# The softmax denominator on VectorE, and two sets of buffers in the output stage

### What is the reference?

```python
x = x + layernorm(rwkv_attention(layernorm(x)))        # a scan over the tokens
x = x + layernorm(ffn_stack(layernorm(x)))             # two layers:
#   h = shift_token(x); q, k, v = split(h @ wqkv); l2norm, rotary
#   o = local attention: windows of 512 queries over the last 1024 keys, masked
#       attn = softmax(sim); out = attn @ v
#   x = x + o @ wo;  h = layernorm(shift_token(x)) @ w1 -> a * gelu(g) -> @ w2
```

### What was edited?

In the attention the sum of the two partial denominators moves from GpSimd to VectorE, and the reciprocal, formed as exp(-ln(s)) on ScalarE, becomes VectorE's reciprocal instruction:

```diff
-                    p.add("g", vn1, inc=True, waits=[st_ex[it]])
-                    t_g1 = p.tok("g")
-                    def vr1(e, s1c=s1c):
-                        return e.activation(s1c, s1c, AF.Ln)
-                    p.add("s", vr1, waits=[t_g1])
-                    def vr2(e, s1c=s1c):
-                        return e.activation(s1c, s1c, AF.Exp, scale=-1.0)
-                    p.add("s", vr2, inc=True)
-                    t_rc = p.tok("s")
+                    p.add("v", vn1, waits=[st_ex[it]])
+                    def vn2(e, s1c=s1c):
+                        return e.reciprocal(s1c, s1c)
+                    p.add("v", vn2)
...
-                    p.add("v", vn3, waits=[t_rc])
+                    p.add("v", vn3)
```

```diff
-        with nc.sbuf_tensor("XO", [128, CH, FT], BF16) as XO, \
-             nc.sbuf_tensor("XOF", [128, CH, FT], F32) as XOF, \
+        with nc.sbuf_tensor("X2", [128, 2, CH, FT], BF16) as X2, \
+             nc.sbuf_tensor("XF2", [128, 2, CH, FT], F32) as XF2, \
...
+                par = fb % 2
+                XO = X2[:, par]
+                XOF = XF2[:, par]
...
-                if fb > 0:
-                    w_lx.append(prev_vgate)
+                if vgate_par[par] is not None:
+                    w_lx.append(vgate_par[par])
...
-                t_lx = p.dma("y", "xo", XO[:], xsp_h[:, :, col:col + FT],
-                             waits=w_lx)
+                t_lx = p.dma("y", f"xo{par}", XO[:],
+                             xsp_h[:, :, col:col + FT], waits=w_lx)
...
                                  waits=wly + [t_lx])
...
-                        if c == 0 and last_pe_tok is not None:
-                            w.append(last_pe_tok)
+                        if c == 0 and tp_par[par] is not None:
+                            w.append(tp_par[par])
```

More of the change, by code:

```diff
@@ L1616, in build @@
                 l, t_prev_writes, t_front, t_gate_prev)
-        with nc.sbuf_tensor("XO", [128, CH, FT], BF16) as XO, \
-             nc.sbuf_tensor("XOF", [128, CH, FT], F32) as XOF, \
-             nc.sbuf_tensor("YF4", [128, CH, FT], BF16) as YF4, \
-             nc.sbuf_tensor("CB4", [128, CH, FT], BF16) as CB4, \
-             nc.sbuf_tensor("SQ4", [128, CH, FT], BF16) as SQ4, \
+        with nc.sbuf_tensor("X2", [128, 2, CH, FT], BF16) as X2, \
+             nc.sbuf_tensor("XF2", [128, 2, CH, FT], F32) as XF2, \
+             nc.sbuf_tensor("Y2", [128, 2, CH, FT], BF16) as Y2, \
+             nc.sbuf_tensor("CB2", [128, 2, CH, FT], BF16) as CB2, \
+             nc.sbuf_tensor("SQ2f", [128, 2, CH, FT], BF16) as SQ2f, \
              nc.sbuf_tensor("TMP4", [128, FT], F32) as TMP4, \
-             nc.sbuf_tensor("RW4", [1, 1536], F32) as RW4, \
+             nc.sbuf_tensor("RW4", [1, 3072], F32) as RW4, \
              nc.sbuf_tensor("OT", [128, 4, D], F32) as OT, \
@@ L1628, in build @@
              nc.psum_tensor("FR0", [128, 512], F32) as FR0, \
-             nc.psum_tensor("FR1", [128, 512], F32) as FR1:
+             nc.psum_tensor("FR1", [128, 512], F32) as FR1, \
+             nc.psum_tensor("FR2", [128, 512], F32) as FR2, \
+             nc.psum_tensor("FR3", [128, 512], F32) as FR3:
+            FRS = [FR0, FR1, FR2, FR3]
             pt_evtok = {0: None, 1: None}
             out_dma_tok = {tc: None for tc in range(4)}
-            last_pe_tok = None
+            vgate_par = [None, None]
+            tp_par = [None, None]
+            ffb_par = [None, None]
             if stage < 2:
@@ L1637, in build @@
                 col = fb * FT
+                par = fb % 2
+                XO = X2[:, par]
+                XOF = XF2[:, par]
+                YF4 = Y2[:, par]
+                CB4 = CB2[:, par]
+                SQ4 = SQ2f[:, par]
+                FRa = FRS[2 * par]
+                FRb = FRS[2 * par + 1]
+                mrow = RW4[0:1, par * 1536:par * 1536 + FT]
+                srow = RW4[0:1, par * 1536 + 512:par * 1536 + 512 + FT]
+                xrow = RW4[0:1, par * 1536 + 1024:par * 1536 + 1024 + FT]
                 w_lx = [t_xsp] + (list(t_front[1:2]) if fb == 0 else [])
-                if fb > 0:
-                    w_lx.append(prev_vgate)
+                if vgate_par[par] is not None:
+                    w_lx.append(vgate_par[par])
                 if fb == 0:
@@ L1652, in build, with c4a @@
                            else [t_prev_writes])
-                    t_ly = p.dma("y", "yf4", YF4[:],
+                    if vgate_par[par] is not None:
+                        wly.append(vgate_par[par])
+                    t_ly = p.dma("y", f"yf4{par}", YF4[:],
                                  ysp_h[:, :, col:col + FT],
                                  waits=wly + [t_lx])
-                    def c4a(e):
+                    def c4a(e, CB4=CB4, YF4=YF4):
                         return e.tensor_copy(CB4[:], YF4[:])
@@ L1659, in build, with s4a @@
                     t_c4 = p.tok("v")
-                    def s4a(e):
+                    def s4a(e, SQ4=SQ4, YF4=YF4):
                         return e.activation(SQ4[:], YF4[:], AF.Square)
@@ L1664, in build, with m0, m1 @@
                     for c in range(CH):
-                        def m0(e, c=c):
-                            return e.matmul(FR0[0:1, 0:FT], cbf("ones1"),
+                        def m0(e, c=c, FRa=FRa, CB4=CB4):
+                            return e.matmul(FRa[0:1, 0:FT], cbf("ones1"),
                                             CB4[:, c, :], start=(c == 0),
                                             stop=(c == CH - 1))
-                        p.add("pe", m0, waits=([t_c4] if c == 0 else ()))
+                        w = []
+                        if c == 0:
+                            w = [t_c4]
+                            if ffb_par[par] is not None:
+                                w.append(ffb_par[par])
+                        p.add("pe", m0, waits=w)
                     for c in range(CH):
-                        def m1(e, c=c):
-                            return e.matmul(FR1[0:1, 0:FT], cbf("ones1"),
+                        def m1(e, c=c, FRb=FRb, SQ4=SQ4):
+                            return e.matmul(FRb[0:1, 0:FT], cbf("ones1"),
                                             SQ4[:, c, :], start=(c == 0),
@@ L1677, in build, with q1, q2, q3 @@
                     t_st4 = p.tok("pe")
[L1678 to L1682, removed]
+                    def q1(e, mrow=mrow, FRa=FRa):
+                        return e.tensor_scalar(mrow, FRa[0:1, 0:FT], 1.0 / D,
                                                None, ALU.mult)
                     p.add("v", q1, waits=[t_st4])
-                    def q2(e):
+                    def q2(e, mrow=mrow, xrow=xrow):
                         return e.tensor_tensor(xrow, mrow, mrow, ALU.mult)
                     p.add("v", q2)
-                    def q3(e):
-                        return e.scalar_tensor_tensor(srow, FR1[0:1, 0:FT],
+                    def q3(e, srow=srow, xrow=xrow, FRb=FRb):
+                        return e.scalar_tensor_tensor(srow, FRb[0:1, 0:FT],
                                                       1.0 / D, xrow,
@@ L1693, in build, with q4 @@
                     t_v4 = p.tok("v")
-                    def q4(e):
+                    def q4(e, srow=srow):
                         return e.activation(srow, srow, AF.Ln,
@@ L1697, in build, with q6 @@
                     p.add("s", q4, waits=[t_v4])
-                    def q6(e):
+                    def q6(e, srow=srow):
                         return e.activation(srow, srow, AF.Exp, scale=-0.5)
@@ L1701, in build, with bb1, bb2 @@
                     t_r4 = p.tok("s")
-                    def bb1(e):
-                        return e.matmul(FR0[:, 0:FT], c32("ones", 0, 1),
+                    def bb1(e, mrow=mrow, FRa=FRa):
+                        return e.matmul(FRa[:, 0:FT], c32("ones", 0, 1),
                                         mrow, start=True, stop=True)
                     p.add("pe", bb1, waits=[t_r4])
-                    def bb2(e):
-                        return e.matmul(FR1[:, 0:FT], c32("ones", 0, 1),
+                    def bb2(e, srow=srow, FRb=FRb):
+                        return e.matmul(FRb[:, 0:FT], c32("ones", 0, 1),
                                         srow, start=True, stop=True)
@@ L1711, in build, with f1, f2, f3 @@
                     for c in range(CH):
-                        def f1(e, c=c):
+                        def f1(e, c=c, YF4=YF4, FRa=FRa):
                             return e.tensor_tensor(TMP4[:], YF4[:, c, :],
-                                                   FR0[:, 0:FT],
+                                                   FRa[:, 0:FT],
                                                    ALU.subtract)
                         w = [t_bc4, t_lx] if c == 0 else []
-                        if c == 0 and last_pe_tok is not None:
-                            w.append(last_pe_tok)
```

(23 more changed lines are left out.)

### What does the profiler show before the change?

The page is one execution under the profiler, slowest core; times in us unless marked ns, Lnnn a source line. Parts: engine busy times, 40 slices in busy tenths (PEclk is TensorE's granted clock), DMA queues, the critical chain, the costliest instruction groups (busy, mean ns, idle before and its releaser), DMA issues.

```text
span 5487.4 us, 44332 instructions; the slowest of 8 cores (5458.6 to 5487.4 us)
## 1 busy us (share of the span) xinstructions
PE 2852.6 (52%) x12576; PEld 1345.5 (25%) x12752; DVE 2047.5 (37%) x4053; ACT 1166.9 (21%) x2565; POOL 87.9 (2%) x302
## 2 busy tenths in 40 slices
PE   2333233323355555556666873555556556678643
PEld 2222222211122222222222331222222222233211
DVE  3566666664132323232322231323233333222334
ACT  0222222211041322223111110323223141111100
POOL 0000000000000000000000000000000000000000
PEclk9666666655655555565788986555565657889865
DMA  6000000001300000000800004000000008000012
GB/s 98 0 1 0 0 1 0 1 0 58 70 1 31 1 31 1 31 0 1 150 16 16 16 1 74 1 31 1 31 0 1 31 1 149 16 16 1 16 54 77
DMA packets 92672, 140.29 MB, mean 26 GB/s; under 512 B 2064, under 2 KB 57616, under 8 KB 92304
## 3 DMA queue, kind: packets, MB, share of 16 engines
q0 software_dynamic: 30176, 61.32, 7.1%
q1 hardware_dynamic: 62256, 76.12, 4.4%
HBM read 156.81 MB, written 33.55 MB: 35 GB/s over the span
## 4 chain that ended last, share of the span: by engine, by line
PE 41%; DVE 31%; ACT 10%; issue 8%; DMA 4%; another core or an unknown queue 3%; DVEq 1%; ACTq 0%; SPq 0%; POOL 0%; POOLq 0%
PE pb_l L1578 6%; PE pa_l L1043 5%; PE pa_l L1317 4%; ACT PRB_l L1214 4%; DVE RRF L1202 3%; PE pba_l L1528 3%; PE pbg_l L1542 3%; PE pb_l L1528 3%; PE pb_l L1542 3%; PE pa_l L1158 2%; DMA YB<-ysp 2%; ACT PRB_l L1218 2%; PE pa_l L1172 2%; PE pb L637 2%
## 5 line engine op out<-in xcount | busy, mean ns | idle before, releaser
L1158 PE MATMUL pa_l<-KR_l,QH_l 64*128 64x512 bf16 x256 | 149.1, 582 | 473.2 <-ACT PRB_l L1218 446.1
L1242 DVE TENSOR_SCALAR PRB_l<-PRB_l,RRF 128x640 bf16<-128x640 bf16 x256 | 98.9, 386 | 693.3 <-ACT RRF L1238 693.3
L1578 PE MATMUL pb_l<-HACT_l,W2P_l 128*128 128x512 bf16 x1378 | 312.3, 386 | 44.9 <-DVE YB L1594 29.4
L1214 ACT ACTIVATE PRB_l<-pa_l,RRF 128x512 bf16<-128x512 f32 x256 | 175.9, 687 | 613.2 <-DVE RRF L1210 613.2
L637 PE MATMUL pb<-XKk,WR 128*128 128x256 bf16 x512 | 72.0, 313 | 381.0 <-ACT KF L671 381.0
L1528 PE MATMUL pba_l<-HB_l,W1I_l 128*128 128x512 bf16 x690 | 176.2, 398 | 156.7 <-DVE HB_l L1505 115.5
L1317 PE MATMUL pa_l<-OH_l,WOF_l 64*128 64x512 bf16 x512 | 220.9, 626 | 32.3 <-DVE YB L1331 27.1
L1059 ACT ACTIVATE SQB_l<-pa_l 128x512 bf16<-128x512 f32 x64 | 38.2, 597 | 884.6 <-PE pa_l L1043 879.9
L1251 PE MATMUL pbf_l<-CBF,PRB_l 128*128 128x128 bf16 x1280 | 177.1, 304 | 94.3 <-ACT PTB_l L1264 67.4
L1018 PE MATMUL pa_l<-WQKV_l,HQ_l 128*128 128x512 bf16 x248 | 71.7, 459 | 249.2 <-DMA MSK_l<-cstbf 136.2
L1202 DVE TENSOR_REDUCE RRF<-pa_l 128x1 f32<-128x512 f32 x256 | 177.2, 692 | 42.7 <-PE pa_l L1183 15.1
(11 more groups left out here) (224 smaller groups left out, 4585.0 us busy)
## 6 DMA issues: line engine op xcount, KB each, us to landing
W1I_l<-w1i POOLq DMA_DIRECT2D x10, 2048.0 KB, 45.1
YB<-ysp SPq DMA_DIRECT2D x16, 1024.0 KB, 9.1
ysp<-YB SPq DMA_DIRECT2D x16, 1024.0 KB, 6.0
W2P_l<-w2p POOLq DMA_DIRECT2D x10, 1024.0 KB, 89.4
RT_l<-rot SPq DMA_DIRECT2D x8, 1024.0 KB, 10.6
out<-OT SPq DMA_DIRECT2D x16, 512.0 KB, 2.6
WQKV_l<-wqkv POOLq DMA_DIRECT2D x2, 3072.0 KB, 31.4
XTOK<-x POOLq DMA_DIRECT2D x1, 4096.0 KB, 32.5
```

Of the source, the lines that this page charges most:

```text
L1158: return e.matmul(sA[:, 0:512], QH[pq:pq + 64, tcp, w0:w0 + 128], KR[pq:pq + 64, tcp, w0:w0 + 512], start=True, stop=False)
L1214: return e.activation(PRB[:, par, 0:512], sA[:, 0:512], AF.Exp, bias=nm, accum_out=s1c)
L1578: return e.matmul(PB_[oc4][:], W2P[:, j, oc * 128:oc * 128 + 128], HACT[:, j, :], start=(j == 0), stop=(j == NJ - 1))
```

### How fast was the old version?

| what | value |
|---|---|
| time, median of 2 runs | 5517.09 us (5497.62 to 5536.56) |
| profiled execution | 5488.97 us, span 5487.4 us on its slowest core |
| busy share of the span | TensorE 52%, weight load 25%, VectorE 37%, ScalarE 21%, GpSimd 2% |
| chain that ended last, by engine | TensorE 41%, VectorE 31%, ScalarE 10%, issue 8%, DMA 4% |
| granted TensorE clock, mean of the slowest core | 0.662 of full speed |

### Faster or slower?

The kernel now needs 2.6% less time.

| what | before | after |
|---|---|---|
| median of all runs | 5511.01 us (10 runs) | 5366.3 us (11 runs) |
| lowest run | 5488.95 us | 5357.53 us |
| span of the profiled execution, slowest core | 5487.4 us | 5357.6 us |
| ratio after / before, undisturbed runs | | 0.974, 95% interval 0.9712 to 0.9767 |

The kernel became 2.6% faster; the forecast was 2.3% (5389 us), and the range of 5345 to 5425 us held the time. The ratios and timelines leave out runs and cores that a lower clock of their die disturbed, so the ratio is not the quotient of the medians.

What follows compares the result with a forecast made beforehand. The prediction took a serial VectorE-ScalarE loop in the attention softmax as the bound: 0.50 us less in each of 256 iterations, 128 us, and 0 us from the last stage, so 5517 - 128 = 5389 us, range 5345 to 5425.

Steps and rivals of the forecast that it cites:

- The loop is serial, and its length is the period: Window attention softmax: the next row maximum stands behind the scaling in VectorE's order, so the chain's waits set the period.
- The size, 0.50 us per iteration: Attention softmax: the way from second exponential to scaling falls from 1.22 to 0.72 us, saving 128 us in 256 iterations.
- The term in doubt: Attention softmax: the 128x1 reciprocal costs an add's 0.16 us; saving is 0.66 us minus its duration.
- The danger that was named: Attention softmax: a slow iterative VectorE reciprocal, say 0.9 us, lengthens each loop by 0.24 us, ending at 5578 us.
- Nobody waits for the earlier transposed copy: Attention: ScalarE's transposed copy comes earlier without gain; TensorE has slack, so the loop stays on VectorE and ScalarE.
- The second set of buffers in the last stage is worth 0 us: Last stage: 0 us, since SyncE still issues the next block's load behind the four stores of the block before.

### Why was the prediction right?

The main cause of the 2.6% is the shorter way from the second exponential to the scaling, inside a loop that VectorE and ScalarE run one after the other 256 times: 1.22 us before, 0.71 after, so an iteration of 4.92 us became 4.41. Over the eight attention blocks the time between the first and the last row maximum fell by 124.7 us, out of 129.8 us between the two profiled spans.

- **The loop is serial, and its length is the period: right.** The argument was that the next row maximum stands behind the scaling in VectorE's order, so that every wait on the way counts in full. With the reciprocal applied three times on VectorE, which lengthens the loop by as much as the change shortens it, the iteration took 4.94 us and the ratio to the kernel before was 1.0002 (0.9949 to 1.0055). That run also speaks against a price of crossing engines beyond its own duration: it has one of the old kernel's three crossings on the way, and is as slow. In four kernels whose way took 1.22, 0.71, 1.23 and 0.84 us, over other engines each time, the rest of the iteration took 3.70 or 3.71 us.
- **The size, 0.50 us per iteration: right to 0.01.** The sum was one hand-off, two short operations and two gaps on VectorE in place of three hand-offs and three operations on GpSimd and ScalarE. The term in doubt was the reciprocal of a 128x1 column, taken as long as an add of that shape, a guess that no row of the kernel before backed; it takes 164 ns, the add 159. The danger that was named, a reciprocal of 0.9 us that would make the kernel slower, did not come. The Trainium skill, page "VectorE: DVE Perf Modes", section "First, the fixed hardware budget", says that VectorE's reciprocal is an iterative divide; on one element per partition this trace shows 5 ns for it beyond an add, and no run here shows what it costs on a long row.
- **Nobody waits for the earlier transposed copy: right.** The change also frees ScalarE to copy the transposed probabilities earlier, and the prediction gave that no worth. With two ScalarE operations put back in the copy's way, but outside the loop, the copy began 0.59 us later in the iteration, the iteration stayed at 4.40 us and the ratio was 0.9721 (0.9628 to 0.9814).
- **The second set of buffers in the last stage is worth 0 us: right.** One block of that stage took 56.45 us with two sets and 56.50 with one; with the softmax change alone the profiled span was 5358.4 us against 5357.6 with both. SyncE issues the next load right behind the stores of the block before, with two sets as with one (5185.81 us, the last store's issue ending at 5185.72), so the buffer that is free earlier is not filled earlier. No run moved the load ahead of the stores.
- **The time itself lay 23 us too high by its starting point.** The 5389 us were counted from 5517, the median of two runs, one of which took 5536.56. Counted from the profiled execution, 5488.97 us, the same saving of 128 us gives 5361, and the profiled execution after took 5359.16.
- **The rest of the difference stays open.** The profiled spans differ by 129.8 us, the lowest runs by 131.4, the medians by 144.7. The change's own mechanism accounts for the first two (256 x 0.51 = 131 us). Of the ten runs before five lie within 11 us of the lowest and five 34 to 118 us above it; of the eleven after nine lie within 17 us. That moves the medians apart, and no experiment was made on why.

The split, too, follows the terms: with the add put back on GpSimd the iteration took 4.54 us, so the reciprocal in place of Ln and Exp gave 0.38 us and the add's move after it 0.13. The split holds for this order. Moving the add alone was not run; from the hand-offs and durations of these traces (0.18 + 0.16 + 0.15 + 0.20 + 0.10 + 0.20 + 0.18 = 1.17 us, against 1.22) it would be worth an estimated 0.05 us, because the way would still go to ScalarE and back.

### What carries over to other kernels?

Where two engines take turns, look for the loop and add up its hand-offs and small operations: at one element per partition an operation cost its own time plus a gap or a hand-off (here 0.16 + 0.10 us on VectorE, 0.19 to 0.20 plus 0.1 to 0.2 elsewhere), so fewer steps on fewer engines shorten the loop, however idle those engines are. Work moved to a busier engine may still pay: VectorE, busy for 37% of the span, took over steps from ScalarE (21%) and GpSimd (2%). The second set of buffers did nothing here because the load that fills it was issued no earlier: before doubling buffers, see in the timeline what stands ahead of the load in its issuer's order.

### What did the runs show of the hardware beyond what was expected?

TensorE's own part of the iteration, the iteration less its wait, became shorter without any change to it: 4.41 - 1.64 = 2.77 us against 4.92 - 1.85 = 3.07. In the attention its granted clock was 0.50 of full speed (1.2 GHz, the lower of its two levels) before and after, and the score matmul took 582 ns in both. But the scaling now ends 0.61 us before the last score matmul does instead of 0.10 (2151.03 and 2151.64 us, against 2206.49 and 2206.59), so the transposes begin 0.09 us after that matmul begins, instead of 0.44 us after it and with a wait of 0.15 us. The last score matmul and the transposes, before and then after:

```profile
2206.30 0.29 PE L1183 MATMUL pa_l<-MSK_l,CBF 128*128 128x128 bf16 x1
2206.74 0.69 PE L1251 MATMUL pbf_l<-CBF,PRB_l 128*128 128x128 bf16 x5 [0.15 <-ACT PTB_l L1264]
```

```profile
2151.35 0.29 PE L1183 MATMUL pa_l<-MSK_l,CBF 128*128 128x128 bf16 x1
2151.44 0.74 PE L1246 MATMUL pbf_l<-CBF,PRB_l 128*128 128x128 bf16 x5
```

The profile puts the 0.15 us down to the transposed copy, which had ended last. With the reciprocal applied three times that copy ended 1.08 us before the transposes, which still began 0.25 us behind the scaling's end, as in the kernel before: so they wait for the scaling, not for the copy.

One attention block before and after (window, its length, busy us and count of each engine, then granted clock, DMA share, GB/s):

```profile
1519.00:1717.00 198.00, 117.89 (x505) 52.62 (x512) 63.68 (x169) 75.09 (x224) 6.17 (x32) 0.50 0.00 1
```

```profile
1518.00:1698.00 180.00, 116.34 (x512) 52.70 (x511) 73.48 (x232) 62.17 (x160) 0.00 (x0) 0.50 0.00 1
```

The shorter part was worth nothing here, since TensorE waits 1.64 us in the iteration for ScalarE's second exponential (240 times in the trace, 401 us in all). GpSimd's hand-off to VectorE, 0.18 us, was as long as ScalarE's to VectorE, and an add of one column took 0.19 us there against 0.16 on VectorE.
